# Expert slots taken in turn from the two halves of the slot table

### What is the reference?

```python
logits = xt @ Wr + br
probs = jax.nn.softmax(logits, axis=-1)
top_p, top_idx = jax.lax.top_k(probs, 2)
weights = top_p / top_p.sum(axis=-1, keepdims=True)
xn = (xt - mu) * jax.lax.rsqrt(var + LN_EPS)
xe = xn[None, :, :] * ln_g[:, None, :] + ln_b[:, None, :]
h = gelu(einsum('end,edh->enh', xe, W1) + b1)     # E=8, D=256, H=1024
y = einsum('enh,ehd->end', h, W2) + b2
out = (weights[:, :, None] * take(y, top_idx)).sum(axis=1)   # out is added to x
```

### What does the change do?

The sequence of slot numbers that the table is made from is no longer 0, 1, 2, ... 55 but 0, 28, 1, 29, ... 27, 55. Everything made from it (expert, first row, whether the expert differs from the one two slots earlier) follows. Nothing else is changed.

```diff
-            pool.iota(slot_number[:, :], pattern=[[1, NS]], base=0, channel_multiplier=0).then_inc(pool_const, 1)
+
+            assert NS % 2 == 0
+            pool.iota(slot_number[:, :].rearrange("o (i s) -> o i s", s=2), pattern=[[1, NS // 2], [NS // 2, 2]], base=0, channel_multiplier=0).then_inc(pool_const, 1)
```

### What did one profiled run look like?

One profiled execution on the slowest core, in us unless ns is written; L12 is line 12 of the kernel. 1 busy time (PEld: TensorE's weight loads), 2 busy tenths in 40 slices (PEclk: granted clock), 3 DMA queues, 4 the chain that ended last, 5 costly groups with the idle time before them and its releaser, 6 DMA issues.

```text
span 3402.8 us, 50990 instructions
## 1 busy us (share of the span) xinstructions
PE 2138.6 (63%) x16714; PEld 1822.7 (54%) x16714; DVE 1652.0 (49%) x5180; ACT 1443.9 (42%) x3212; POOL 1194.9 (35%) x1155
## 2 busy tenths in 40 slices
PE   4525445544544454455445543679998599999999
PEld 3413334333433343334334332567878599999999
DVE  4315445544544454455445544777675444444343
ACT  2323234323332333233234323456676456656565
POOL 2343443443344334433443443112334222222223
PEclk8756666666666666666666666689999799999999
DMA  6633433333333334333433333222222544542742
GB/s 153 160 94 94 113 100 84 100 111 97 93 99 105 97 90 114 103 85 94 114 100 93 89 110 93 92 79 76 86 69 70 181 139 142 144 138 48 235 143 39
DMA packets 212396, 363.03 MB, mean 107 GB/s; under 512 B 43798, under 2 KB 147568, under 8 KB 203300
## 3 DMA queue, kind: packets, MB, share of 16 engines
q0 software_dynamic: 63840, 151.61, 18.9%
q1 hardware_dynamic: 147716, 207.08, 18.4%
q10 hardware_dynamic: 576, 1.09, 0.1%
HBM read 431.90 MB, written 95.53 MB: 155 GB/s over the span
## 4 chain that ended last, share of the span: by engine, by line
PE 34%; another core or an unknown queue 30%; DVE 13%; issue 9%; ACT 6%; DMA 5%; SPq 2%; DVEq 1%; POOL 1%; ACTq 0%; POOLq 0%
PE bank L918 10%; PE bank L1094 6%; PE bank L1095 6%; PE bank L1096 6%; DMA expert_mem<-expert_rows 3%; DVE edge_mem L984 2%; PE bank L907 2%; DVE win_mem L1010 1%; DMA edge_mem<-in_x 1%; ACT edge_mem L817 1%; ACT layer_hid L1189 1%; DVE seg_max L1021 1%; ACT layer_mem L1188 1%; PE bank L504 1%
## 5 line engine op out<-in xcount | busy, mean ns | idle before, releaser
L727 POOL DMA_INDIRECT edge_mem<-node_table,src_col x880 | 837.7, 952 | 1193.9 <-PE bank L918 924.2
L918 PE MATMUL bank<-edge_mem 128*128 128x264 f32 x1760 | 547.7, 484 | 4.7 <-DVE edge_mem L984 3.3
L1094 PE MATMUL bank<-expert_rounded 128*128 128x256 f32 x1792 | 518.6, 289 | 0.0
L1095 PE MATMUL bank<-expert_rounded 128*128 128x256 f32 x1792 | 513.4, 286 | 0.0
L1096 PE MATMUL bank<-expert_rounded 128*128 128x256 f32 x1792 | 513.3, 286 | 0.0
L918 PEld LDWEIGHTS bank<-edge_mem 128*128 128x128 f32 x1760 | 423.6, 246 | 107.3 <-issue 5.8
L1031 DVE TENSOR_TENSOR exponent<-edge_mem,bank 128x128 f32<-128x128 f32 x55 | 15.8, 288 | 937.7 <-remote 935.5
L833 ACT CAST cand<-bank 128x128 bf16<-128x128 f32 x55 | 14.8, 268 | 1028.3 <-remote 1014.3
L1791 POOL DMA_INDIRECT out<-expert_mem,slot_tok x112 | 189.9, 1695 | 552.6 <-DVE expert_mem L1729 462.9
L907 PE MATMUL bank<-cand,edge_mem 128*128 128x9 bf16 x2640 | 81.2, 169 | 471.0 <-DVE cand L1044 444.9
L907 PEld LDWEIGHTS bank<-cand,edge_mem 128*128 128x128 bf16 x2640 | 75.5, 104 | 522.0 <-DVE cand L1044 495.0
(11 more groups left out here) (230 smaller groups left out, 4112.1 us busy)
## 6 DMA issues: line engine op xcount, KB each, us to landing
expert_rounded<-split_w SPq DMA_DIRECT2D x224, 1024.0 KB
split_w<-piece_hi SPq DMA_DIRECT2D x72, 256.0 KB
split_w<-piece_lo SPq DMA_DIRECT2D x72, 256.0 KB
piece_full<-in_L_ffn_W SPq DMA_DIRECT2D x64, 256.0 KB
expert_mem<-expert_rows SPq DMA_DIRECT2D x56, 265.0 KB, 3.4
edge_mem<-node_table,src_col POOLq DMA_INDIRECT x880
node_table<-win_mem SPq DMA_DIRECT2D x12, 544.0 KB, 3.6
xn_in<-turned SPq DMA_DIRECT2D x49, 128.0 KB
```

The lines of the kernel that those rows point to most:

```text
L727: pool.indirect_dma_start(gath[g % NGB][:, t, :], None, node_table, bass.IndirectOffsetOnAxis(ap=src_col[:, k, t % 2:t % 2 + 1], axis=0)). ...
L918: ins = pe.matmul(bank[5 + at % 3][:, 0:AGG], onehot[g % 2][:, 2 * k + j, :], gath[g % NGB][:, 2 * k + j, 0:AGG], start=(j == 0), stop=(j ...
L1094: pe.matmul(out_ap, s_hi, m_lo, start=start, stop=False)
L1095: pe.matmul(out_ap, s_lo, m_hi, start=False, stop=False)
```

### How long did it take before?

| | before |
|---|---|
| time, median of 3 | 3402.61 us |
| profiled execution: its time, its span | 3403.99 us, 3402.8 us |
| granted TensorE clock, mean | 0.748 |
| TensorE matmul busy | 2138.6 us (63%) |
| VectorE, ScalarE, GpSimd busy | 1652.0, 1443.9, 1194.9 us |
| the three expert and layer product lines (L1094 to L1096) | 1792 matmuls of 128x256 each, 286 to 289 ns |
| L1624 and its unconditional twin, `expert_rounded<-split_w` | 224 issues of 1024 KB |
| L1650, `expert_mem<-expert_rows` | 56 issues of 265 KB |
| HBM read, written | 431.90 MB, 95.53 MB |

### What was expected?

The prediction took TensorE to bound the expert stage at 11.95 us a slot and expected the roughly 44 us lost at seven pauses to go: 3402.6 - 44 = 3358.6 us. It predicted 3359 us, range 3353 to 3371.

### What happened to the run time?

Run time went down by 1.3%.

The kernel takes 3357.49 us (median of 6 runs, 3355.36 to 3360.51) where the kernel before takes 3401.48 us (median of 6, 3398.11 to 3403.97). The ratio is 0.9872, with a 95% interval of 0.9859 to 0.9885: 44.0 us less.

A forecast was written before the change was run, and what follows sets the result against it.

The forecast's parts named there:

- The size, 44 us: Expert stage, slot 3 to slot 55: 665.8 us against 52 x 11.95, 621.4 us, so about 44 us lost and recoverable.
- Which part is waiting and which is the clock: Expert changes: rows land late, then a 14.86 us slot at clock 0.77; all seven pauses and the low clock go.
- Six lone changes in place of seven double ones: Weight reloads in the new order: six changes of 4 MB replace seven of 8 MB, none on neighbouring places.
- The rows queue behind them: At an expert change, W2 and the next W1 are issued together, 4 MB, and the next slot's rows queue behind.
- The reading of 11.07 us: At an expert change, rows were said to land 11.07 us after the wait for them began, DMA share 0.86.
- A lone 2 MB delays nothing: Start of each change before: its 2 MB delayed nothing the chain shows; the new order issues 2 MB per iteration.
- milder miss: New order's six changes: rows still come late behind 2 MB, six losses of 2 us, giving 3371 us.
- The way to end slower: Expert stage without pauses: granted clock lowered to mean 0.91, about 66 us more, about 3425 us; chance of slower 0.02.

### Why was the prediction right, and where its account was incomplete?

The expert stage ran at 11.95 us a slot, bound by TensorE, with seven interruptions. Main cause of the gain: in the old order both weight sets change on neighbouring slots, and SyncE asks for W2 of the first and W1 of the second together, 4 MB, at the start of a slot, with 12 us until the second W1 and the next rows are needed. The next rows then land 3.9 us late, and where they are in time the W1 holds TensorE up. The new order has no neighbouring changes. Two runs of the new order with the same 14 reloads and the same 207 MB on the queue show it: with the reloads spread over lone places it keeps its whole gain (0.986 of before), with them in seven pairs it loses nearly all (0.999).

**The size, 44 us: right.** The prediction counted 52 slots between two transposes in the chain, 665.8 us, against 52 times the undisturbed 11.95 us, and took the surplus of 44 us as the gain. The stretch now takes 622.0 us, 43.8 less, and the medians differ by 44.0 us. With no reloads at all it takes 621.4 us, so the floor was rightly read off the undisturbed slots. The size rests on this sum and did not need the right account of what came late.

**Which part is waiting and which is the clock: right in kind.** The waits of TensorE for rows add up to 28.1 us in seven pauses. The remaining 16 us of the 44 are matmuls at a lower clock behind a pause: the stretch's 5203 matmuls keep TensorE busy for 637.6 us before and 621.8 us after, at a mean granted clock of 0.97 and 1.00; in the 5 us after one pause the clock was 0.50 (1.2 GHz), and 23 matmuls started where 44 do at full clock. Without pauses this part goes too.

**Six lone changes in place of seven double ones: right.** The places were worked out by counting transposes between the pauses. SyncE's queue moved 33.56 MB less, which is eight sets of 4.19 MB. With the reloads left out altogether it moves another 25.16 MB less, the six sets of the new order.

**"The rows queue behind them": true, but half of the cause.** This step of the prediction named the rows alone as what comes late. In the old order with the rows asked for one slot earlier they were in time everywhere, and yet the kernel kept 31 of the 44 us (ratio 0.9965): seven pauses of 2.9 us stood behind the transposes, at the first product, in place of seven of 4.0 us ahead of them. With W1 asked for ahead of W2, half a slot earlier, the old order ran with no pause and took 3356.95 us, 0.9873 of before, the same as the new order. The W1 of the second set was thus the second late transfer, hidden behind the first because TensorE reaches the transposes before the product. (The trace gives no landing time of a W1; that it was this one follows from what the product waits for, its rows having been ready 4 us before, and from the pause going when the W1 was asked for earlier.) The forecast did not suffer, as the new order relieves both; that much was luck.

**The reading of 11.07 us: worded wrongly.** The prediction took it as the time since the wait for the rows began. It runs from their issue, at 2740.92 us, to their landing. Their issue was itself 4.8 us behind the start of the slot at 2736.2 (2700.31 + 3 x 11.95). 4.8 + 11.1 = 15.9 us stand against 11.95, and that is the pause of 3.9 us.

**A lone 2 MB delays nothing: nearly.** At the changed kernel's place 42 the rows were issued 4.0 us into the slot and took 8.23 us behind a W1 of 2 MB: 12.2 us against 11.95, a pause of 0.2 us. With 14 lone reloads there were four such pauses, 1.3 us in all. The prediction's milder miss, 2 us at each of six changes, did not come about, but the margin is close to nil.

**The way to end slower, a clock lowered to a mean of 0.91 over a stage without pauses: did not happen.** The granted clock over the stretch is 1.00, and the gain in the stretch is the forecast one to within 0.5 us.

### What carries over to other kernels?

A small load that stands behind bulk loads in one issuing order has their transfer time in front of it; set the time between asking for the load and needing it against the bytes ahead of it. Two ways to give a burst room are equivalent here, fewer bytes at once by another order of the work, or asking half a slot earlier; the second was a swap of two calls. When a trace shows one late transfer, look at what was asked for together with it: taking away the first wait may only uncover the next one. A pause can have the low clock behind it as a second price, here 16 us on 28 us of seven pauses of about 4 us each. The price is not fixed: a pause of 2.2 us in one run had it and one of 2.7 us in another had not.

### What did the runs show of the hardware that was not expected?

- Rows of 265 KB land 3.4 us after their issue in the median of the kernel before, 8.0 to 8.7 us where they held TensorE up behind a lone 2 MB, and 10.2 to 12.0 us behind 4 MB. The Trainium skill, "DMA: Bandwidth & Descriptors", "Queues, rings and completion order", says that each DMA engine takes descriptors in the order of their ring; these landings agree with it.
- A wait for these weights has no releaser in the profile. With the rows asked for early it stands as "issue", 20.5 us in seven times, although TensorE had nothing to do. Such an "issue" of 2.2 to 3.4 us ahead of a matmul was a wait that the profile can't name.
- Surplus loads of 33.6 MB, spread well, cost the stage only 1.8 us (623.8 against 622.0 us), and TensorE's busy time in it was 622.5 against 621.8 us: its products were slowed by no more than 0.7 us by the weights arriving beside them.
